# A ring of expert weights that begins one slot earlier, other counts of filler transposes in the last W2, and moments ahead of a copy

### Which function is being tuned?

```python
x = x + layernorm(attn(layernorm(x)))          # gated recurrence over 1024 steps, 8 heads of 64
h = layernorm(x)                               # (4, 1024, 256)
# ffn: 16 slot queries attend to h, one expert of 16 for each slot, then h attends to the slots
o = q + mha(q, h, h)                           # (4, 16, 256)
n = layernorm(o)
u = silu(einsum('besd,edf->besf', n, W1) + b1) # E = 16 experts, D = 256, F = 1024
g = silu(einsum('besd,edf->besf', n, Wg) + bg)
o = o + einsum('besf,efd->besd', u * g, W2) + b2
x = x + layernorm(mha(h, o, o))
```

### What does the change do?

It puts pieces 26, 27 and 28 in slots 2, 0 and 1 instead of 0, 1 and 2, changes the counts of filler transposes around the last W2 pieces, adds four inside the last piece, and computes tile 0's moments before the copy of the last transposed tile.

```diff
 SLOT_OF = [SLOTS if n == PARTED else n - (n > PARTED) if n < PLACES else (n - PLACES) % RING for n in range(PIECES)]
+SLOT_OF[PARKED:PARKED + 3] = [2, 0, 1]
...
             def unpark(i):
                 act.wait_ge(parked_in, GROUP)
-                act.wait_ge(piece_used, 1)
+                act.wait_ge(piece_used, SLOT_OF[PARKED] + 1)
...
             f_normalise(1)
+            f_moments(0)
             f_transposed_last()
-            f_moments(0)
...
                 for c in range(FC // 4):
                     if last and c == FC // 8:
+                        keep_clock(4, to=2)
                         weights(g, 2, n)
...
                     if g == GROUPS - 2:
-                        keep_clock((0, 0, 6, 8)[n], to=2)
+                        keep_clock((0, 0, 6, 10)[n], to=2)
                     down_part(g, n)
...
             def down_last():
                 pe.wait_ge(at_made, GROUPS)
+                keep_clock(10, to=2)
                 down_part(GROUPS - 1, 0)
                 down_turn(GROUPS - 2)
-                keep_clock(12, to=2)
+                keep_clock(8, to=2)
                 down_part(GROUPS - 1, 1)
-                keep_clock(10, to=2)
+                keep_clock(11, to=2)
                 down_part(GROUPS - 1, 2)
-                keep_clock(9, to=2)
+                keep_clock(11, to=2)
                 down_part(GROUPS - 1, 3)
```

More of the change, by code:

```diff
@@ L1111, in unpark @@
                 dve.wait_ge(parked_in, GROUP)
-                dve.wait_ge(piece_used, 1)
+                dve.wait_ge(piece_used, SLOT_OF[PARKED] + 1)
                 nc.vector.tensor_copy(quarter(SLOT_OF[PARKED], i), bank[PARK_BANK + i]).then_inc(parked_out, 1)
```

### What does the profiler show before the change?

How to read it: one execution, slowest core, us unless ns; L and a number is a source line. 1 busy time by engine, 2 the same in 40 slices (tenths; PEclk the granted TensorE clock), 3 DMA queues, 4 the chain that set the end, 5 groups by cost and what they waited for, 6 DMA issues and landing times.

```text
span 201.2 us, 3484 instructions; the slowest of 8 cores (198.4 to 201.2 us)
## 1 busy us (share of the span) xinstructions
PE 179.0 (89%) x1284; PEld 117.4 (58%) x1284; DVE 96.5 (48%) x265; ACT 81.2 (40%) x192; POOL 52.5 (26%) x86
## 2 busy tenths in 40 slices
PE   5898999999999999698799999999997895899890
PEld 4696678667767777576573333523543462567770
DVE  5779614985388986977334132022303330001753
ACT  2588258457366369884302202020344300000741
POOL 1338460279328474723101000000000000000134
PEclk9999699999999999999999999999999999589999
DMA  6899999999997997997997999999999999990003
GB/s 128 272 312 352 324 349 345 334 349 347 314 309 200 347 265 266 350 319 275 273 287 300 275 270 321 309 370 321 345 329 356 352 337 335 350 312 23 0 0 106
DMA packets 11271, 57.00 MB, mean 283 GB/s; under 512 B 1212, under 2 KB 3006, under 8 KB 5366
## 3 DMA queue, kind: packets, MB, share of 16 engines
q1 hardware_dynamic: 11254, 56.78, 86.0%
HBM read 56.25 MB, written 0.52 MB: 282 GB/s over the span
## 4 chain that ended last, share of the span: by engine, by line
PE 56%; DMA 21%; DVE 8%; ACT 5%; issue 3%; SPq 3%; POOL 2%; ACTq 0%; DVEq 0%; POOLq 0%
DMA slots<-in_experts 16%; PE bank L1204 14%; PE bank L1455 10%; PE bank L1293 6%; PE bank L1484 5%; DMA st.dwkt<-in_d_wkt 5%; PE bank L1376 3%; PE bank L1274 2%; PE bank L1316 2%; PE bank L1469 1%; ACT scores.p L631 1%; PE bank L1249 1%; SPq L351 1%; PE bank L1492 1%; ACT scores.squared L597 1%
## 5 line engine op out<-in xcount | busy, mean ns | idle before, releaser
L1455 PE MATMUL bank<-slots,small 128*1 128x512 f32 x248 | 28.2, 592 | 1.7 <-DMA slots<-in_experts 1.7
L523 POOL TENSOR_TENSOR vb<-small,cst 128x128 f32<-128x128 f32 x2 | 0.8, 411 | 80.5 <-ACT small L788 80.5
L1484 PE MATMUL bank<-slots,small 128*1 128x256 f32 x256 | 16.3, 394 | 3.4 <-DMA slots<-in_experts 3.4
L1293 PE MATMUL bank<-wo,q 128*128 128x256 f32 x64 | 16.5, 389 | 0.2 <-DVE q L903 0.2
L1376 PEld LDWEIGHTS bank<-cst 128*128 128x128 f32 x109 | 13.2, 153 | 5.3 <-issue 5.2
L1376 PE MATMUL bank<-cst 128*128 128x128 f32 x109 | 16.3, 295 | 0.0
L1455 PEld LDWEIGHTS bank<-slots,small 128*1 128x1 f32 x248 | 5.6, 83 | 18.2 <-issue 16.0
L442 POOL TENSOR_TENSOR small<-small 128x2 f32<-128x2 f32 (+1 forms) x17 | 12.0, 708 | 10.7 <-DVE small L836 6.0
L474 POOL TENSOR_TENSOR q<-q,st 128x256 f32<-128x256 f32 (+1 forms) x12 | 11.5, 956 | 11.7 <-DVE st L896 11.5
L1204 PE MATMUL bank<-xt,wq 128*128 128x512 f32 (+1 forms) x60 | 13.5, 362 | 0.7 <-DVE wq L854 0.7
L1204 PE MATMUL bank<-xt,wk 128*128 128x512 f32 (+1 forms) x54 | 14.1, 401 | 0.0
(11 more groups left out here) (237 smaller groups left out, 333.9 us busy)
## 6 DMA issues: line engine op xcount, KB each, us to landing
slots<-in_experts SPq DMA_DIRECT2D x46, 1024.0 KB, 17.2
x<-in_x SPq DMA_DIRECT2D x4, 256.0 KB, 7.3
slots<-in_experts SPq DMA_DIRECT2D x2, 512.0 KB, 30.4
wq.raw<-in_wqkv SPq DMA_DIRECT2D x1, 512.0 KB, 6.3
wk.raw<-in_wqkv SPq DMA_DIRECT2D x1, 512.0 KB, 7.4
wv.raw<-in_wqkv SPq DMA_DIRECT2D x1, 512.0 KB, 8.5
wo<-in_wo SPq DMA_DIRECT2D x1, 512.0 KB, 10.4
x<-in_experts SPq DMA_DIRECT2D x1, 512.0 KB, 5.6
```

The lines of the kernel that those rows point to most:

```text
L1293: ins = nc.tensor.matmul(bank[OUT_BANK[g]][:, 0:D], q[b][:, c, j * P:(j + 1) * P], wo[:, c], start=False, stop=c == CH - 1)
L1455: ins = nc.tensor.matmul(bank[2 * w + n][32 * j:32 * j + 1], hcur[:, part, g * GROUP + j:g * GROUP + j + 1], mats[j], start=part == 0, sto ...
L1484: ins = nc.tensor.matmul(y_bank[32 * j:32 * j + 1, 0:D], at[g == GROUPS - 1][:, n * FC // 4 + c, j:j + 1], mats[:, c, j], start=n + c == 0 ...
```

### How long did it take before?

| | us |
|---|---|
| time before, median of 3 | 210.75 (204.34 to 211.03) |
| profiled execution, its own time | 203.01 |
| its span, slowest core | 201.2 (cores 198.4 to 201.2) |
| mean granted TensorE clock of that core | 0.975 |
| PE busy | 179.0 (89%) |
| DVE / ACT / POOL busy | 96.5 / 81.2 / 52.5 |
| DMA | 57.00 MB, mean 283 GB/s |
| chain of waits: PE / DMA / DVE / ACT | 56% / 21% / 8% / 5% |

### Did it help?

New time over old: 0.9861, so faster.

The change takes the kernel to 0.9861 of its time before, 95% interval 0.9832 to 0.9890; its median is 201.76 us (201.67 to 204.61), beside 207.78 us (204.34 to 211.03) of the kernel before in the same comparison. So the gain is 1.4% of about 204.6 us, 2.8 us (2.3 to 3.4), and not the difference of the medians.

The account below looks back on a forecast made before the run. The prediction took the stream of 1 MB expert pieces, at some 340 GB/s from 112 us, to bound the kernel where the change acts. Gains of 0.9 + 0.8 + 0.5 = 2.2 us took 210.75 to 208.5 us, range 201.5 to 210.8.

Parts of the forecast that it names:

- the base: Whole kernel: the time before, 210.75 us, from which 2.2 us of gains were taken to give 208.5 us.
- The stream starts 0.9 us earlier: Start of the expert-piece stream: the ring's opening piece waits for the first expert piece, not the second; 0.9 us gained.
- The copies out of PSUM start two pieces later at no cost: Around the first eight expert pieces: copies start later, but what needs them comes after all eight; no cost.
- The clock drops to 0.50 ahead of the last matrix; ten transposes hold it; 0.8 us gained: Last W2 matrix: ten transposes ahead of its first piece should hold TensorE's clock; 0.8 us gained, four inside the last piece included.
- The last piece landed near 181.3 us and TensorE was 1.5 us behind: End of the stream: last piece landed near 181.3 us, last product ended at 182.8; only TensorE's lag counts.
- The moments ahead of the last copy: 0.5 us: Tail: with the moments first, the last squares bound the last rate, ending near 197.7 instead of 198.3 us; 0.5 us gained.
- The sum, 2.2 us: Whole kernel: gains of 0.9 at the stream's start, 0.8 at its end and 0.5 at the tail, 1%.
- The way to the other side: Last W2: clock falls anyway, fifteen more transposes at 0.22 us cost 3.3 us against 1.4 gained elsewhere; 212.7 us.

### Why was the prediction right, and which terms were off?

The prediction said about 1% faster, 2.2 us, 208.5 us in a range of 201.5 to 210.8, and most likely within 2%. Measured were 1.4% (1.1 to 1.7), 2.8 us, and a median of 201.76 us. The direction, the size of the gain and the range held, the range by 0.3 us at its lower end and only because it carried the spread of the three times before; the point missed by 6.7 us. The step that failed is the last one, the base: 2.2 us taken off the median of 210.75 gives 208.5, taken off the lowest of the three times, 204.34, it gives 202.1. That the sum came so near is in part luck, since one term was too small by 0.4 us, and the others are known to about half a microsecond.

The main cause of the gain is a stream of expert pieces that ends sooner behind the first expert product, with TensorE closer behind it. Over 66 cores of nine traces (before, after, the whole change run again, and kernels with one part of the change alone or left out) the last half piece lands 1.15 us sooner wherever the ring opens with the first piece's slot (72.06 against 73.21 us), and the last W2 ends 0.63 us sooner behind that landing with all the new filler counts (0.81 against 1.44 us). The rest is the tail: with the moments moved it is 0.56 us shorter up to the last residual and 0.4 us shorter behind it (2.17 against 2.56 us to the end of the span). Together that is 2.7 us, within the measured 2.3 to 3.4. The trace of the change itself gives 2.9 against that of before. What is shown part by part is these stretches; a ratio of its own was clear of no change for the ring alone.

- *The stream starts 0.9 us earlier, since the ring waits for the first expert piece and not the second.* Right. The first issue of a piece behind the first expert product stood 1.10 us behind the product's start with the new ring and 1.96 with the old one, on every core of nine traces. In the five microseconds behind that start the cores moved 278 GB/s with the new ring and 239 with the old one; that is 0.19 MB more, by an estimate 0.6 us at the 332 GB/s that core 6 of the kernel before moved from 112 to 181 us (the prediction had some 340 without a pause; in 112 to 120 us it was 297). The landing gained 1.15 us; the spread between executions (0.6 us between two traces of the same upstream code) covers the difference, and nothing here tells more of it. With the ring alone the kernel took 0.9933 of the time before (0.9880 to 0.9986), from three times.
- *The copies out of PSUM start two pieces later at no cost.* Right. Nothing behind them got longer: the eight pieces take 7.09 us before and after, and the next transposes start 6.98 us behind the first product on every core of both traces.
- *The clock drops to 0.50 ahead of the last matrix; ten transposes hold it; 0.8 us gained.* Right, and the size about right: 0.97 us between the two traces, 0.63 us pooled. With the old counts the clock fell on 21 of 28 cores in this stage, with all the new ones on 1 of 32, and with only ten fillers put ahead of the last matrix on 0 of 6, where the twelve transposes behind them took 1.51 us in place of 2.80. The Trainium skill (TensorE: Matmul & The Clock Gate, Part 1: The HAM clock gate) says that this gate has two ratios only, half and full; the traces agree in this stretch, with 0.50 (1.2 GHz) in it and 1.00 (2.4 GHz) on either side.
- *The last piece landed near 181.3 us and TensorE was 1.5 us behind.* Wrong reading. Near 181.3 the traffic thins out, and the queue's last transfers are 0.75 MB of other weights. By issue and time to landing the last half piece was there at 180.4 us and the lag was 2.4 us on that core. The lag that must remain is 0.6 us, one half piece's product. Most cores with a held clock are within 0.2 us of that, but 8 of the 37 lag by 0.9 to 1.5 us with the clock at 1.00, so the fillers behind landed pieces are not free.
- *The moments ahead of the last copy: 0.5 us.* Right in mechanism, too small. Up to the last residual it was 0.56 us on all 8 cores of the changed kernel (6.41 to 5.85 us), and the same 5.85 on 6 cores with the moments moved alone. Behind it the end of the span comes sooner too, 2.15 us from the last residual in place of 2.49, and 2.17 against 2.56 over all traces, which no term had. The four stores are now issued over 2.6 us (195.2 to 197.8) where it was 1.6 (197.3 to 198.9); that this spacing is the reason is not shown.
- *The sum, 2.2 us.* It adds terms as if each stood by itself, and that is not settled. The lag alone agrees: with the new ring and the old counts it was 1.36 and 1.46 us, not longer than the 1.20 and 1.66 with both old. Landing and lag together do not: they fell by 0.5 us with the new ring alone, 0.2 us with new fillers alone and 1.9 us with both, in means of two or three traces each. The times don't help: with the old ring put back the changed kernel took 203.54 to 205.69 us, with the old fillers put back 202.55 to 204.54, and the whole change beside them 203.38 to 204.20.
- *The way to the other side: the clock falls all the same and fifteen more transposes cost 3.3 us.* It happened on one core of 32, after a wait of 2.06 us for the piece ahead, at less than 1 us: lag 1.03 there.

A cost that the prediction did not have, and that is not shown: the stretch behind W2, up to the first read product, took 8.21 us on cores with a full clock and 8.6 to 10.7 on those where it fell. It fell on 5 of 8 cores after the change and on 2 of 8 before, but over all traces the stretch is 8.60 us with the new counts and 8.66 with the old.

### What carries over to other kernels?

Where a queue of transfers paces a stage, look for the last time it ran dry, since what opens it again one product sooner moves everything behind it, and read landings from issue and time to landing rather than from where traffic thins out. Filler transposes belong ahead of the wait in which the clock falls: ten there made the twelve behind it 1.3 us shorter. Read a tail to the end of the span and not only to its last result: 0.4 us of this gain came behind the last residual. Compare stretches between two events of one core, on all cores and over several traces, where the ends of a span are a microsecond or more apart by themselves.

### What did the runs show of the hardware?

The clock was lost within one wait for a piece and came back late: on core 6 of the kernel before a piece's products ended at 169.1 us and the next began at 172.0; the granted clock fell at about 170.6 and was back only at about 177.5, though TensorE worked from 172 on. First the clock through that stretch before, then after the change (core 4, same windows):

```profile
170.00:171.00 1.00, 0.00 (x0) 0.00 (x0) 0.00 (x0) 0.00 (x0) 0.00 (x0) 0.81 0.90 320
171.00:174.00 3.00, 1.98 (x17) 0.60 (x17) 0.00 (x0) 0.00 (x0) 0.00 (x0) 0.50 0.97 369
174.00:177.00 3.00, 3.00 (x15) 3.00 (x16) 0.16 (x1) 0.00 (x0) 0.00 (x0) 0.50 1.02 284
177.00:178.00 1.00, 1.00 (x15) 0.42 (x17) 0.00 (x0) 0.00 (x0) 0.00 (x0) 0.77 0.88 242
```

```profile
170.00:171.00 1.00, 0.99 (x10) 0.76 (x7) 0.00 (x0) 0.19 (x1) 0.00 (x0) 1.00 1.00 377
171.00:174.00 3.00, 1.96 (x25) 1.29 (x26) 0.16 (x1) 0.00 (x0) 0.00 (x0) 1.00 0.99 350
174.00:177.00 3.00, 2.85 (x33) 1.81 (x30) 0.00 (x0) 0.00 (x0) 0.00 (x0) 1.00 0.96 343
```

Nor is it the same from core to core: with the same program some cores fall and some do not (21 of 28 with the old counts), so a count of fillers changes how often it happens. The whole change run again has one core on which it fell while the ten ran, after a wait of 2.06 us for the piece ahead of them; they took 2.16 us:

```profile
169.66 1.04 PE L1486 MATMUL bank<-slots,small 128*1 128x256 f32 x16 [2.06 <-DMA slots<-in_experts]
170.63 2.16 PE L1377 MATMUL bank<-cst 128*128 128x128 f32 x10
172.73 1.81 PE L1486 MATMUL bank<-slots,small 128*1 128x256 f32 x16
```

A third value of the granted clock is in the traces as well. On cores 2 and 3 of three of the nine it was 0.81 in most of the last 50 us, and there a piece's 16 products took 1.23 us in place of 1.04. Here is core 3 of the kernel with the ten alone, first the stretch with its clock, then the products of one piece in it:

```profile
172.00:174.00 2.00, 2.00 (x24) 0.96 (x22) 0.00 (x0) 0.37 (x1) 0.00 (x0) 0.81 1.02 332
...
172.33 1.23 PE L1484 MATMUL bank<-slots,small 128*1 128x256 f32 x16
```
